# Scale rows by a store and a broadcast load on GpSimd's queue in place of spreading, TensorE transposes and copies

**Profile.** One profiled execution on the slowest core, in us unless ns is written; L12 is line 12 of the kernel. 1 busy time (PEld: TensorE's weight loads), 2 busy tenths in 40 slices (PEclk: granted clock), 3 DMA queues, 4 the chain that ended last, 5 costly groups with the idle time before them and its releaser, 6 DMA issues.

```text
span 3521.5 us, 50650 instructions; the slowest of 8 cores (3506.6 to 3521.5 us)
## 1 busy us (share of the span) xinstructions
PE 3459.6 (98%) x16096; PEld 1555.7 (44%) x16096; DVE 2284.7 (65%) x2913; ACT 1749.2 (50%) x1644; POOL 152.5 (4%) x141
## 2 busy tenths in 40 slices
PE   7999999999999999999999999999999999999998
PEld 3444444444444444444444444444444444444444
DVE  2337888888888888788666666666666553626352
ACT  2118999999999999433444344343344321101010
POOL 1210000000000000233000000000000000000000
PEclk9999999999999999999999999999999999999999
DMA  9411343211111112688999898989989567869683
GB/s 315 135 52 30 61 76 61 52 32 36 40 37 40 37 34 75 184 209 212 271 242 254 218 235 236 272 222 257 229 219 252 154 206 259 281 220 311 221 290 120
DMA packets 521887, 588.65 MB, mean 167 GB/s; under 512 B 354464, under 2 KB 453152, under 8 KB 494752
## 3 DMA queue, kind: packets, MB, share of 16 engines
q1 hardware_dynamic: 516640, 560.25, 56.4%
q0 software_dynamic: 4992, 25.17, 4.8%
HBM read 430.02 MB, written 111.28 MB: 154 GB/s over the span
## 4 chain that ended last, share of the span: by engine, by line
PE 89%; DMA 4%; DVE 3%; issue 1%; ACT 1%; SPq 1%; POOL 0%; DVEq 0%; ACTq 0%; POOLq 0%
PE pS L1128 22%; PE pV L1008 12%; PE pS L989 12%; PE pV L1128 11%; PE pS L1162 8%; PE pM L908 6%; PE pV L1162 5%; PE pS L1074 5%; PE pS L884 2%; PE pS L869 2%; DMA hraw<-h_d 1%; DVE hraw L1595 1%; DVE pvraw L1339 1%; DMA slab<-w2T_d 1%; PE pV L869 1%
## 5 line engine op out<-in xcount | busy, mean ns | idle before, releaser
L1774 ACT ACTIVATE pring<-pS,betaM 128x1024 bf16<-128x1024 f32 x1024 | 1097.3, 1115 | 90.3 <-PE pS L989 81.2
L1128 PE MATMUL pS<-xqT,wT 128*128 128x512 bf16 x3744 | 817.9, 379 | 1.0 <-DMA wT<-wqi 1.0
L989 PE MATMUL pS<-qh,k_fm 128*128 128x512 bf16 x2048 | 610.2, 380 | 3.8 <-ACT pring L1774 2.2
L1008 PE MATMUL pV<-pring,v_tm 128*128 128x512 bf16 x2048 | 603.1, 379 | 7.7 <-DVE pvraw L1339 7.6
L1128 PEld LDWEIGHTS pS<-xqT,wT 128*128 128x128 bf16 x3744 | 366.3, 98 | 442.7 <-issue 1.4
L1128 PE MATMUL pV<-xqT,wT 128*128 128x512 bf16 x1888 | 419.0, 380 | 2.9 <-DVE rowb L1457 2.6
L1162 PE MATMUL pS<-slab,hq 128*128 128x512 bf16 x1848 | 406.6, 381 | 6.2 <-DVE hq L1609 3.2
L908 PE MATMUL pM<-xo,wq 128*128 128x512 bf16 x1024 | 383.6, 381 | 2.9 <-DMA wq<-wqb 2.9
L1395 DVE TENSOR_TENSOR tree<-pring 128x2048 bf16<-128x2048 bf16 x256 | 312.4, 1221 | 34.4 <-ACT pring L1774 23.0
L1008 PEld LDWEIGHTS pV<-pring,v_tm 128*128 128x128 bf16 x2048 | 198.1, 98 | 253.0 <-issue 22.7
L989 PEld LDWEIGHTS pS<-qh,k_fm 128*128 128x128 bf16 x2048 | 194.9, 97 | 259.5 <-issue 98.6
(11 more groups left out here) (118 smaller groups left out, 2657.6 us busy)
## 6 DMA issues: line engine op xcount, KB each, us to landing
wraw<-w SPq DMA_DIRECT2D x88, 1024.0 KB, 6.8
slab<-w2T_d SPq DMA_DIRECT2D x128, 704.0 KB, 10.0
w2raw<-w SPq DMA_DIRECT2D x64, 704.0 KB, 7.4
h_d<-hst SPq DMA_DIRECT2D x176, 256.0 KB, 3.4
hraw<-h_d SPq DMA_DIRECT2D x32, 1408.0 KB, 10.2
stg<-xb SPq DMA_DIRECT2D x32, 1024.0 KB, 12.1
w2T_d<-w2Ts SPq DMA_DIRECT2D x16, 1408.0 KB, 8.6
wq<-wqb POOLq DMA_DIRECT2D x32, 512.0 KB, 6.9
```

What stands on the lines that cost most here:

```text
L989: i = e.matmul(m.pS[k % 2][:, th * 512:(th + 1) * 512], key, m.qh[n % 2][:, th * 512:(th + 1) * 512], start=True, stop=True)
L1008: i = e.matmul(m.pV[:, th * 512:(th + 1) * 512], val, m.pring[:, sl + th * 512:sl + (th + 1) * 512], start=(j == 0), stop=(j == NS - 1))
L1128: i = e.matmul(pGU[s % 3][:, gu * 512:(gu + 1) * 512], m.wT[p % 2][gu][:, c * 128:(c + 1) * 128], m.xqT[:, c * T + k * 512: c * T + (k + 1 ...
L1774: e.activation(m.pring[:, (k % 12) * TG:(k % 12 + 1) * TG], m.pS[k % 2][:], AF.Exp, bias=m.betaM[n % 2][:, kb:kb + 1], scale=1.0).then_inc ...
```

**Old kernel.**

| what | before |
|---|---|
| time, median of 3 | 3528.66 us |
| profiled execution, time / span of the slowest core | 3523.11 / 3521.5 us |
| TensorE busy | 3459.6 us (98%) |
| VectorE busy | 2284.7 us (65%) |
| ScalarE busy | 1749.2 us (50%) |
| GpSimd busy | 152.5 us (4%) |
| transposes of rows, line 1062 (tokens) / line 1106 (others) | 16 / 32, 0.27 us each |
| GpSimd's DMA queue | 4992 packets, 25.17 MB |
| inverse sums in the attention: store of 4 KB, then a broadcast load of 512 KB (SyncE) | load lands in 4.3 us |

**Reference program.**

```python
def _quant_dequant(v, axis):
    scale = jnp.max(jnp.abs(v), axis=axis, keepdims=True) / 127.0
    scale = jnp.maximum(scale, 1e-08)
    q = jnp.clip(jnp.round(v / scale), -127.0, 127.0)
    return q * scale
...
x = _layernorm(x + attention(x, wq, bq, wk, bk, wv, bv, wo, bo))
xq = _ste(x, axis=-1)                    # one scale for each token
w1q = _ste(w_gate_up, axis=-1)           # one scale for each output row
gate_up = jnp.einsum('bsh,oh->bso', xq, w1q)
gate, up = gate_up[..., :I], gate_up[..., I:]        # I = 5632
hq = _ste(silu(gate) * up, axis=-1)      # one scale for each token
w2q = _ste(w_down, axis=-1)              # one scale for each output row
x = _layernorm(x + jnp.einsum('bsi,oi->bso', hq, w2q))
```

**Change tried.** The spreading, the transposes and the copies go. In their place GpSimd's queue stores the scales as single words (`columns_out`) to a small array in HBM and loads them back as a row on all partitions (`row_in`).

```diff
-                if ob == 0 and tt in (6, 10, 14):
-                    if tt == 6:
-                        e.wait_ge(v_pv, NH)
-                    x_row(tt // 4 - 1, m.rows_tmp, banks[4])
...
-            if s == 2:
-                wait_free(0)
-                x_row(3, m.hst[3], pMh[0])
-                free[0] = (v_xr, 4)
             if ee == 2:
                 h_max(0)
-            if ee == 3:
-                row(h_job[0])
...
-                if n == 1:
-                    row(s2_job[t4])
                 if n == 2 and t4 < 3:
                     h_max(t4 + 1)
-                if n == 3 and t4:
-                    row(h_job[t4])
...
-            e.wait_ge(a_row, h_job[tt // 4] + 1)
+            e.wait_ge(ld_hr, 16 * (tt // 4 + 1))
             e.tensor_tensor(hr3, hr3, bcast3(
                 m.rowb[:, tt * 128:(tt + 1) * 128], HI2),
                 ALU.mult).then_inc(v_hx, 1)
...
             e.wait_ge(p_gu, s + 1)
+            if s < 4:
+                e.wait_ge(ld_xr, 16 * (k + 1))
...
                     if tt < 4:
-                        e.wait_ge(a_row, s2_job[ob] + 1)
+                        e.wait_ge(ld_wr, 16)
...
+        def columns_out(row, cols, n):
+            return e.dma_start(out=bass.AP(row.tensor, row.offset,
+                                           [[1, 128], [128, n]]), in_=cols,
+                               allow_slow_non_contiguous=True)
+        def row_in(dst, row, n):
+            return e.dma_start(out=dst, in_=bass.AP(row.tensor, row.offset,
+                                                    [[0, 128], [1, n]]))
...
+            if tt in (5, 9, 13):
+                x_out(tt // 4 - 1)
+            if tt in (6, 10, 14):
+                x_in(tt // 4 - 1)
+        x_out(3)
         e.wait_ge(a_x2, NT)
         e.memset(m.hmax[:], 0.0).then_inc(g_hz, 1)
+        x_in(3)
...
+        def h_out(g4):
+            e.wait_ge(v_hs, 5 * g4 + 5)
+            columns_out(m.hrow_d[g4], m.rra[:, g4 * 4:g4 * 4 + 4],
+                        4).then_inc(st_hr, 16)
+        def h_in(g4):
+            e.wait_ge(v_gt, NST - 7 + 2 * g4 + 1)
+            if g4:
+                e.wait_ge(ld_hr, 16 * g4)
+            e.wait_ge(st_hr, 16 * (g4 + 1))
+            row_in(m.rowb[:, g4 * 512:(g4 + 1) * 512], m.hrow_d[g4],
+                   512).then_inc(ld_hr, 16)
+        e.wait_ge(v_w2s, 5 * NC)
+        columns_out(m.w2row_d, m.s2a[:, 0:NC], NC).then_inc(st_wr, 16)
+        h_out(0)
+        h_in(0)
+        e.wait_ge(a_abs, NST)
+        for q in range(NST - 4, NST):
+            e.wait_ge(st_h[q % 4], 16 * (q // 4 + 1))
+        e.wait_ge(st_wr, 16)
+        row_in(m.s2row[:], m.w2row_d, C).then_inc(ld_wr, 16)
+        for g4 in range(1, NT // 4):
+            h_out(g4)
+            h_in(g4)
```

More of the change, by code:

```diff
@@ L105, in __init__ @@
         self.rrow_d = dram("rrow_d", [2, 8, 128], F32, "Internal")
+        self.xrow_d = dram("xrow_d", [4, 512], F32, "Internal")
+        self.hrow_d = dram("hrow_d", [4, 512], F32, "Internal")
+        self.w2row_d = dram("w2row_d", [4, 512], F32, "Internal")
         BASE = 16512
@@ L124, in __init__ @@
         self.onesb = const("onesb", 128, BF16, 2)
-        self.onesf32 = const("onesf32", 128)
         self.idf32 = const("idf32", 128)
@@ L202, in __init__ @@
                      at("q16i1", R3 + 67584, C, BF16)]
-        self.rows_tmp = at("rows_tmp", R3 + 57344, 512, F32)
         self.wraw = ([at("wraw0", R3, C, F32)] +
@@ L244, in __init__ @@
                     for i in range(6)]
-        self.rtmp = at("rtmp", 22528, 512, F32)
         self.yt = [at(f"yt{i}", o, C, F32)
@@ L317, in _program @@
     hpos = {th: n for n, th in enumerate(hseq)}
-    h_job = [0, 5, 6, 7]
-    s2_job = [1, 2, 3, 4]
     def rbuf(r):
@@ L414, in _program @@
     st_out = m.sems("st_out", 4)
+    st_xr = m.sem("st_xr")
+    ld_xr = m.sem("ld_xr")
+    st_hr = m.sem("st_hr")
+    ld_hr = m.sem("ld_hr")
+    st_wr = m.sem("st_wr")
+    ld_wr = m.sem("ld_wr")
     p_k = m.sem("p_k")
@@ L425, in _program @@
     p_wo = m.sem("p_wo")
-    p_xr = m.sem("p_xr")
     p_gu = m.sem("p_gu")
     p_hm = m.sem("p_hm")
-    p_row = m.sem("p_row")
     p_y = m.sem("p_y")
@@ L441, in _program @@
     a_abs = m.sem("a_abs")
-    a_cols = m.sem("a_cols")
-    a_row = m.sem("a_row")
     a_sd2 = m.sem("a_sd2")
@@ L471, in _program @@
     v_xi = m.sem("v_xi")
-    v_xc = m.sem("v_xc")
-    v_xr = m.sem("v_xr")
     v_wm = m.sem("v_wm")
@@ L496, in _program @@
     g_hz = m.sem("g_hz")
-    ONESB, ONESF, C1536, CEPS, CSC, ESEL0, ESEL = range(1, 8)
+    ONESB, C1536, CEPS, CSC, ESEL0, ESEL = range(1, 7)
     def st_index(what, o, cc):
@@ L1054, in tensor @@
             values(NK - LAG + i)
[L1057 to L1064, removed]
         e.wait_ge(ld_wo, 16)
@@ L1097, in h_max @@
             free[0] = (v_hs, 5 * g4 + 1)
[L1099 to L1108, removed]
         for s in range(NST):
@@ L1115, in tensor @@
                 if gu == 0:
-                    if k == 3 or s == 0:
-                        e.wait_ge(v_xr, k + 1)
                     if s >= 3:
@@ L1120, in tensor @@
                     elif s == 0:
-                        e.wait_ge(v_xr, 3)
+                        e.wait_ge(v_pv, NH)
                     else:
@@ L1166, in tensor @@
                 mm.then_inc(p_y, 1)
-                if n == 1:
-                    row(s2_job[t4])
                 if n == 2 and t4 < 3:
                     h_max(t4 + 1)
-                if n == 3 and t4:
-                    row(h_job[t4])
     def vector(e):
         e.memset(m.onesb[:], 1.0).then_inc(v_set, 1)
-        e.memset(m.onesf32[:], 1.0).then_inc(v_set, 1)
         e.memset(m.c1536[:], 1536.0).then_inc(v_set, 1)
@@ L1437, in x_int @@
                             ALU.subtract).then_inc(v_xi, 1)
[L1439 to L1458, removed]
         for tt in range(NT):
@@ L1469, in vector @@
                     v_bn, 1)
[L1470 to L1473, removed]
                 if ob == 1 and tt:
@@ L1548, in inner @@
                 e.wait_ge(tr_x[1], 8 * NT)
-            elif s == 3:
-                e.wait_ge(p_xr, 4)
             e.scalar_tensor_tensor(m.hst[s % 4][:],
@@ L1569, in h_scale @@
             e.wait_ge(p_hm, g4 + 1)
-            if g4:
-                e.wait_ge(a_row, h_job[0] + 1)
             e.tensor_reduce(m.qsc[:, 0:4],
@@ L1659, in vector @@
                 inner(0)
-                x_cols(3, m.hst[3])
-            if s == 2:
-                x_row(3, pMh[0])
             e.wait_ge(p_gu, s + 1)
+            if s < 4:
+                e.wait_ge(ld_xr, 16 * (k + 1))
             if s >= 2:
@@ L1829, in inner_abs @@
                          scale=1.0).then_inc(a_abs, 1)
[L1831 to L1851, removed]
         for s in range(NST):
@@ L1880, in scalar @@
                          scale=m.s1a[:, 2 * p:2 * p + 1]).then_inc(a_silu, 1)
[L1881 to L1885, removed]
         inner_abs(NST - 1)
@@ L1891, in scalar @@
                 tt = tg * 4 + t4
[L1892 to L1896, removed]
                 if ob == NOB - 1 and hf == 1:
@@ L1907, in scalar @@
                                      a_ln, 1)
[L1908 to L1916, removed]
     def gpsimd(e):
@@ L1958, in gpsimd, with x_out, x_in @@
                                 cast_wo, 16)
+        def columns_out(row, cols, n):
[5 more added lines that the diff above has]
+                                                    [[0, 128], [1, n]]))
+        def x_out(k):
+            e.wait_ge(v_sx, 4 * k + 4)
+            columns_out(m.xrow_d[k], m.sx_all[:, k * 4:k * 4 + 4],
+                        4).then_inc(st_xr, 16)
+        def x_in(k):
+            if k == 0:
+                e.wait_ge(v_at, NH)
+                e.wait_ge(st_at[0], 16 * NH // 2)
+                e.wait_ge(st_at[1], 16 * NH // 2)
+            else:
+                e.wait_ge(ld_xr, 16 * k)
+            e.wait_ge(st_xr, 16 * (k + 1))
+            row_in(m.rowb[:, k * 512:(k + 1) * 512], m.xrow_d[k],
+                   512).then_inc(ld_xr, 16)
         e.wait_ge(ld_bo, 16)
```

**Effect.** Slower: a run takes 3.4% more time than it did.

The changed kernel is slower: against the kernel before it takes 1.0338 times as long, with a 95% interval of 1.0309 to 1.0368. Two executions took 3650.17 and 3650.85 us, where the kernel before has a median of 3528.89 us. The profiled execution took 3650.17 us, its span 3648.2 us.

A forecast was written before the change was run, and what follows sets the result against it. TensorE, busy 98% of the span, was taken as the bound. Of 9.3 us at face value 3.5 remained, less about 1 us each for first inner row and second-weight broadcast: about 2 gained, 3526.5 us, 8 in 10 between 3518.5 and 3533.

The forecast's parts named there:

- The sizes of store and load: First inner row: store of single words and broadcast load in series, about 14 us for the pair, 1 us late.
- The step that failed: Pricing of stores and loads: only the first inner row and the second-weight scales' broadcast got a cost, about 1 us each.
- the broadcast of the second-weight scales: Moves 1 MB while hraw loads already hold up VectorE; costs another 1 us or so.
- The way to the slower side: Word stores take 8 us or more, first inner row 8 us late, about 3536 us; slower by over 0.2%: 0.12.
- The transposes: Twelve sets on TensorE, about 5.3 us; with the fourth token row 9.3 us at face value, of which 3.5 us remains.
- The gain that comes back: After the fourth token row: the 4.5 us won is idled again waiting for a transposed weight tile.
- the three sets in the output projection: Three of the eight transpose sets whose removal still gains TensorE time, 0.44 us each.

**Why the prediction was wrong.**

The main cause, shown: the scales of neighbouring partitions were stored as single words next to each other in HBM. Such a store of 512 or 2048 words takes 17 to 27 us from GpSimd's queue, and while it is in flight the other transfers of the core crawl (47 GB/s in 14 us of the output projection, where the kernel before moved 189). With all nine stores left out and the loads kept, the kernel took 3524.74 us, where the kernel before took 3521.7 to 3525.75 us; with the same number of words stored 512 bytes apart, 1.0007 times the kernel before (0.9995 to 1.0020), and 64 bytes apart 3527.57 us; with the stores added to the kernel before and read by nobody, 3599.34 us. The changed kernel itself took 3650 us.

- **The sizes of store and load.** The first inner row is the quantiser of the inner activations for the first 512 tokens; before the change VectorE used it 13 us after its scales were computed. The prediction allowed about 14 us for its store and load together, 1 us late. It measured 29.6 us: about 24 for the store and 5 for the load. The load was judged rightly, from the broadcast load of the attention that landed in 4.3 us. That pair's store puts 128 neighbouring words of each of 8 partitions into HBM, while the new one puts single words of 128 partitions side by side; the prediction took no price for that from any row, and no row of the kernel before had one.
- **The step that failed.** The prediction counted a store as a delay for whoever waits for its row. It therefore priced only the store of the first inner row, and gave the other eight stores no cost, because their readers come later; of the loads it priced the broadcast of the second-weight scales, at 1 us. But the first three stores of token scales, for rows that are read much later, cost TensorE 11.3, 11.6 and 13.4 us of waiting in the output projection, through residual tiles that came late: one such tile, asked for 1.4 us behind a store, landed in 23.8 us, where 6.6 us was usual before. What a transfer does to the others in flight was the missing term of the sum, and it is the largest: the stores that nobody reads cost 75 us of the 125 us between the changed kernel and the one before. The rest, some 50 us, came only in the kernel that also waits for the rows, nearly all of it in the two feed-forward matmuls. There TensorE waited 10.4 us at the late first inner row and 12.2 and 6.9 us for slabs of second weights behind the others, but the parts were not measured apart.
- **The way to the slower side** named scattered word stores of 8 us or more, and 3536 us. Its kind was right and its size was not: the stores took two to three times as long, and it, too, counted only the row that VectorE waits for.
- **The transposes.** That removing twelve sets of transposes would give next to nothing stands. The prediction let 3.5 us of their 9.3 us remain and took 1 us each for the late inner row and the second-weight scales from it; that is 1.5 us, which it rounded up to 2. With the loads alone, or with the words 512 bytes apart, they are removed too, and the time is that of the kernel before within its uncertainty. The 2 us that were predicted to remain do not show; the interval with the words apart reaches from 1.8 us faster to 7 us slower.
- **The gain that comes back.** The 4.5 us that TensorE lost around the fourth token row, near the start of the first feed-forward matmul, were to return as a wait for a transposed weight tile, which was 0.98 us before. With the words 512 bytes apart TensorE's timeline has, on the slowest core,

```profile
1698.46 13.02 PE L1099 MATMUL pS<-xqT,wT 128*128 128x512 bf16 x47 [8.22 <-DMA wT<-wqi]
```

and the matmul behind the tile starts at the same time as on the slowest core before, 1698.5 against 1698.95 us. All eight cores have such a wait, of 6.0 to 8.2 us, and the whole stage takes 1224.3 to 1231.7 us on them, against 1223.0 to 1224.5 us before. This part was right: the tile's own chain sets that point, not the row. The wait is longer than the 5.5 us that were to be expected (0.98 and 4.5), and the stage begins 1.7 us earlier on the slowest core (1658.1 against 1659.8 us): the three sets in the output projection, 1.3 us that the prediction let stand, seem to go into the same wait, though cores differ by more than that.

- **GpSimd's queue.** It was the first suspect, since the change moves work there, and it is cleared as the cause of the slow stores: from ScalarE's queue the same stores took 17.6 to 31.1 us and the kernel 3613.58 us, and from GpSimd's queue, stored as runs of 16 and 64 bytes, they took 1.8 to 9.3 us and the kernel 3530.75 us. Why the kernel with ScalarE's queue is 37 us quicker than the changed one stays open; there three of the stores also go out together and not one after another.

In the Trainium skill, the page "DMA: Bandwidth & Descriptors" says under "Specifications" that transfers below 512 bytes make the DMA engine read, modify and write. By itself that would make single words slow wherever they lie, and the traces do not agree: words 64 or 512 bytes apart landed in 2.5 to 2.9 us for a token row. It agrees with what was seen if such a read and write of one short stretch has to be done before the next one can begin; no run here shows that directly.

What stays open: whether the number of words in 64 bytes decides, or that they come from different DMA engines. Four partitions that wrote 16 bytes each into the same 64 bytes landed in 2.8 us. Why a store of 2048 words takes no longer than one of 512 (19.9 against 17.4 to 19.5 us) would follow if separate stretches are served side by side, which was argued, not shown.

**What to carry to other kernels.**

A column of scales (one word for each partition) should not be stored to HBM so that words of neighbouring partitions lie next to each other: store each partition's words as one run and let the reader take the other order, or leave 64 bytes from word to word. What it costs to read spaced words back, or to put the order right, no run shows: with the words apart the loads read another array, and with the runs the rows came in the wrong order. A small transfer must be priced by what it does to the transfers in flight as well as by its own latency, above all where one queue carries all loads and TensorE is 98% busy. And before work is moved off the busiest engine, look at what ends the wait behind it: here taking away twelve sets of transposes gained nothing that could be measured even with the stores made harmless.

**What the runs showed of the hardware.**

A store of 2 KB, less than a thousandth of what the kernel moves in any stage, slowed the DMA engines of its core to 31 GB/s for 6 us and more, while they counted as 97% busy with packets of another queue. The busy share of DMA alone therefore does not tell that data moves: packets, bytes and time must be read together.

The waits cost more than their length, since TensorE's granted clock falls in them and comes back late. Windows of the changed kernel around a stall of 13.4 us in the output projection, the third of its kind (stretch, its length, busy time of PE, PEld, DVE, ACT and POOL with their instructions in brackets, granted clock, DMA share, GB/s):

```profile
1661.00:1675.00 14.00, 13.89 (x65) 6.36 (x65) 6.76 (x10) 3.45 (x4) 0.00 (x0) 1.00 1.06 22
1675.60:1689.10 13.50, 0.09 (x1) 0.01 (x1) 2.05 (x4) 2.60 (x2) 3.60 (x3) 0.61 0.89 151
1689.10:1704.40 15.30, 15.23 (x64) 6.66 (x66) 13.70 (x20) 4.19 (x3) 6.95 (x7) 0.90 0.73 171
```

TensorE was busy and at 1.00, 2.4 GHz, ahead of the stall. The mean of 0.61 over the stall, in which it was idle, mixes the two levels, 2.4 and 1.2 GHz, and the 64 matmuls behind it take 15.3 us at 0.90. At the full clock 256 of them took 55.42 us in the kernel before, so 64 take 13.9: 1.4 us more for this one stall.
